# A graph network layer with attention: the last, partial tile of x and of the result moved as 112 rows and one row

## What was changed

EVEN is LAST rounded down to a multiple of 16, 112 here. The last tile of x is loaded by two transfers in place of one, the first of 112 rows, the second of one row, and the last tile of the result is stored in the same manner. Both transfers of each pair are issued by SyncE's queue, one right behind the other. The counts in the waits are raised to fit.

```diff
     LAST = N - (NT - 1) * P
+    EVEN = LAST // 16 * 16
@@ block.sync
-            sp.dma_start(xs[0:LAST, NT - 1, :], x_d[(NT - 1) * P:N, :]).then_inc(s_x, 16)
-            sp.wait_ge(s_x, 32)
+            sp.dma_start(xs[0:EVEN, NT - 1, :], x_d[(NT - 1) * P:(NT - 1) * P + EVEN, :]).then_inc(s_x, 16)
+            sp.dma_start(xs[EVEN:LAST, NT - 1, :], x_d[(NT - 1) * P + EVEN:N, :]).then_inc(s_x, 16)
+            sp.wait_ge(s_x, 48)
@@
             for it in range(NT):
-                rows = P if it < NT - 1 else LAST
+                rows = P if it < NT - 1 else EVEN
                 sp.wait_ge(s_fin, it + 1)
                 sp.dma_start(out_d[it * P:it * P + rows, :], ybuf[0:rows, it % 2, :]).then_inc(s_out[it % 2], 16)
-            sp.wait_ge(s_out[0], 16 * -(-NT // 2))
+            it = NT - 1
+            sp.dma_start(out_d[it * P + EVEN:N, :], ybuf[EVEN:LAST, it % 2, :]).then_inc(s_out[it % 2], 16)
+            sp.wait_ge(s_out[0], 16 * (-(-NT // 2) + 1))
             sp.wait_ge(s_out[1], 16 * (NT // 2))
@@ block.vector
                 if w == 0:
-                    dve.wait_ge(s_x, 32)
+                    dve.wait_ge(s_x, 48)
```

## The computation

```python
h = jnp.maximum(_layernorm(x, axis=-1), 0.0)
xr = jnp.einsum('nd,rde->rne', h, W_rel)            # 3 relations, 512 x 512 each
msg = xr[edge_type, src] + b_rel[edge_type]
agg = jax.ops.segment_sum(msg, dst, num_segments=625)
xs = jnp.einsum('nd,tde->tne', h, W_self)           # 3 node types
x = x + relu(xs[node_type, arange(625)] + b_self[node_type] + agg)

h = jnp.maximum(_layernorm(x, axis=-1), 0.0)
Q, K, V = jnp.split(h @ W_qkv.T + b_qkv, 3, axis=-1)   # 8 heads of 64
# attention of each receiver over its edges, softmax by segment
x = x + msg.reshape(625, 512) @ W_ff.T + b_ff          # the result, 625 x 512
```

## Where the time went without the edit

| | before |
|---|---|
| median of 3 runs | 356.4 us (356.36 to 357.42) |
| the profiled execution, its own time | 356.73 us |
| span of its profile | 354.9 us |
| busy time of TensorE | 310.8 us (88%) |
| busy time of VectorE | 218.2 us (61%) |
| busy time of ScalarE | 143.0 us (40%) |
| last piece of VectorE's work (L911) | starts 342.41 us, takes 0.69 us |
| last store issued (L340) | 343.13 us |
| mean granted clock | 0.962 |

### Profiler output for the unedited kernel

The page is one execution under the profiler, slowest core; times in us unless marked ns, Lnnn a source line. Parts: engine busy times, 40 slices in busy tenths (PEclk is TensorE's granted clock), DMA queues, the critical chain, the costliest instruction groups (busy, mean ns, idle before and its releaser), DMA issues.

```text
span 354.9 us, 7072 instructions
## 1 busy us (share of the span) xinstructions
PE 310.8 (88%) x2604; PEld 263.8 (74%) x2604; DVE 218.2 (61%) x493; ACT 143.0 (40%) x276; POOL 71.9 (20%) x90
## 2 busy tenths in 40 slices
PE   2428499989999999999899999999899999999940
PEld 1428388868887778867788789998788888888830
DVE  5595999999982333432536962876857575757210
ACT  1008232513022333243333451777765665746210
POOL 5002350550800501461001330320001010101010
PEclk9965899999999999999999999999999999999995
DMA  4061303030030210003330000000000000000000
GB/s 141 23 238 62 121 8 117 3 121 4 2 121 6 71 51 0 2 3 120 121 117 1 0 0 2 2 0 1 3 2 0 31 2 31 2 31 2 30 6 22
DMA packets 7303, 14.35 MB, mean 40 GB/s; under 512 B 598, under 2 KB 614, under 8 KB 7258
## 3 DMA queue, kind: packets, MB, share of 16 engines
q1 hardware_dynamic: 6900, 13.17, 11.1%
q10 hardware_dynamic: 358, 0.57, 0.5%
HBM read 12.46 MB, written 1.28 MB: 39 GB/s over the span
## 4 chain that ended last, share of the span: by engine, by line
PE 75%; DVE 9%; issue 5%; ACT 4%; DMA 2%; DVEq 1%; PEldq 1%; SPq 0%; POOL 0%; ACTq 0%
PE banks L1093 23%; PE banks L1039 8%; PE banks L1079 8%; PE banks L1170 7%; PE banks L1156 6%; PE banks L1145 6%; PE banks L957 5%; PE banks L1190 4%; DVE src_hot L706 2%; DMA raw<-in_L_gnn_W_qkv_dram 2%; PE banks L1180 1%; PE banks L1069 1%; PE banks L1056 1%; PE banks L1025 1%; ACT w_hl L440 1%
## 5 line engine op out<-in xcount | busy, mean ns | idle before, releaser
L706 DVE TENSOR_SCALAR src_hot<-iota,edge_keys 128x640 f16<-128x640 f16 x120 | 51.7, 484 | 0.0
L957 PE MATMUL banks<-dst_hot,src_hot 128*128 128x96 f16 x600 | 34.1, 223 | 18.5 <-DVEq L724 12.6
L373 POOL TENSOR_TENSOR w_hl<-raw,w_hl 128x512 fp32r<-128x512 f32 x24 | 32.0, 1359 | 83.1 <-ACT w_hl L440 83.1
L957 PEld LDWEIGHTS banks<-dst_hot,src_hot 128*128 128x128 f16 x600 | 31.7, 108 | 22.1 <-issue 21.6
L875 DVE CUSTOM_DVE_ANT_0 s_sb<-banks,mask_add 128x640 f32<-128x640 f32 x40 | 32.6, 822 | 22.2 <-PE banks L1145 22.1
L1093 PE MATMUL banks<-w_hl,hT 128*128 128x512 f32 x180 | 45.2, 400 | 0.0
L579 ACT ACTIVATE p_sb<-s_sb,neg_max 128x640 f32<-128x640 f32 x40 | 32.9, 823 | 17.3 <-DVE neg_max L875 17.3
L1093 PEld LDWEIGHTS banks<-w_hl,hT 128*128 128x128 f32 x180 | 32.8, 189 | 6.5
L1039 PE MATMUL banks<-adjT,h 128*128 128x320 f16 x240 | 33.8, 299 | 0.4 <-DVE zT_even L759 0.4
L449 ACT ACTIVATE adjT<-banks 128x480 f16<-128x480 f32 x20 | 11.3, 567 | 51.2 <-PE banks L971 51.2
L1039 PEld LDWEIGHTS banks<-adjT,h 128*128 128x128 f16 x240 | 23.0, 98 | 10.5 <-issue 1.0
(11 more groups left out here) (143 smaller groups left out, 474.8 us busy)
## 6 DMA issues: line engine op xcount, KB each, us to landing
raw<-in_L_gnn_W_self_dram SPq DMA_DIRECT2D x3, 1024.0 KB, 5.5
raw<-in_L_gnn_W_rel_dram SPq DMA_DIRECT2D x3, 1024.0 KB, 5.6
raw<-in_L_gnn_W_qkv_dram SPq DMA_DIRECT2D x3, 1024.0 KB, 5.5
xs<-in_x_dram SPq DMA_DIRECT2D x1, 1024.0 KB
raw<-in_L_gnn_W_ff_dram SPq DMA_DIRECT2D x1, 1024.0 KB, 5.5
out_dram<-ybuf SPq DMA_DIRECT2D x4, 256.0 KB, 2.0
bv_rows<-in_L_gnn_b_qkv_dram ACTq DMA_DIRECT2D x1, 256.0 KB
bff_rows<-in_L_gnn_b_ff_dram ACTq DMA_DIRECT2D x1, 256.0 KB
```

The source lines that it names most:

```text
L373: nc.gpsimd.tensor_tensor(w_hl[q % 2][:, 1, kt], raw[q % 2][:, kt], w_hl[q % 2][:, 0, kt].bitcast(F32), ALU.subtract).then_inc(s_wlo, 1)
L706: nc.vector.tensor_scalar(src_hot[:, par, k, :], iota[:, 0, :], edge_keys[:, 0, bass.ds(c + k, 1)], None, ALU.is_equal).then_inc(s_src[par ...
L957: ins = mm(banks[:, w % 2, jt * R * WIN:(jt + 1) * R * WIN], src_hot[:, par, k, jt * P:(jt + 1) * P], dst_hot[:, par, k, :], start=(first ...
```

## On the chip

Change in run time: -2.6%.

| | before | after |
|---|---|---|
| median | 356.91 us (356.36 to 357.70, 4 runs) | 347.49 us (347.00 to 348.79, 4 runs) |
| ratio | | 0.9739, 95% interval 0.9709 to 0.9769 |
| span of the profile | 354.9 us | 345.2 us |
| last piece of VectorE's work starts | 342.41 us | 341.82 us |
| busy time of TensorE | 310.8 us | 309.9 us |

The kernel became 9.4 us faster by the medians. The busy times hardly moved; what went is time at the end in which no engine worked.

The account below looks back on a forecast made before the run. The prediction took the kernel's end to be bound only by its last store, moved by one DMA engine. From 356.4 us it took off 9.0 us, giving 347.4 us, 8 times in 10 between 346.3 and 348.7 us.

Parts of the forecast that it names:

- What bound the end: End of kernel: nothing but the last store binds; issued at 343.1 us, SyncE waits 11.1 us while no engine works.
- Why one engine: Last store: 113 rows share no factor with 16, so one DMA engine moves all; 112 should spread as 128 do.
- The size: Last store: 11.1 us plus 0.25 us of issue becomes about 2.35 us, 9.0 us less.
- The single row: Second part of the last store: issued about 0.33 us after the 112 rows, needs about 2.0 us to land.
- the 113 rows at 26 GB/s: Last store before the change: 113 rows of 2 KB (231 KB) at 26 GB/s take 8.9 us.
- The load of x: Kernel start: SyncE's 13.8 us wait shrinks some 8 us, counted as nothing; VectorE's own order holds its read at 20.1 us.
- The other side: Last store: 112 rows stay on one engine, only added issues are paid, about 356.8 us; chance of slower 0.02.

## Review

### Why the prediction was right

**What bound the end.** The prediction said that nothing bounds the end of this kernel but its last store, which one DMA engine moved alone. That is the main cause, and it held: 9.1 of the 9.7 us between the two spans are that store's transfer, whose 112 rows now run on 16 engines where 113 rows ran on one. Before, SyncE waited 11.1 us for it, with a DMA share of 0.07 (one of 16 engines) and 26 GB/s for most of that time. After, it waits 1.5 us, with a share of 0.60 and 174 GB/s. From the store's issue to the end of the span it was 11.8 us and is 2.7 us. With the store alone split, the kernel took 347.8 us against 357.12 us (ratio 0.9741, interval 0.9721 to 0.9761), the whole gain of the change (0.9739).

**Why one engine.** The prediction read it off the number of rows: 113 shares no factor with 16. Split into 97 and 16 rows, with two transfers in flight, the store was still slow (a wait of 9.2 us, 26 GB/s), so 112 rows are not fast because there are two transfers or because there are fewer rows. Split into 110 and three rows it was fast (a wait of 1.9 us, a share of 0.61), though 110 shares only the factor 2 with 16. Beside one packet for each row, the 113 rows had one small packet, a full tile of 128 rows 16, and the pair of 112 rows and one 17, and the pair of 110 and three rows 14, which reads as one for each engine: 16 + 1 and 11 + 3. So the reason that the prediction gave, no common factor with 16, is too narrow, though it tells 113 from 112 rightly: what fits every count seen here is the largest divisor of the row count up to 16. 113 and 97 are prime, 110 has 11, 112 has 16. The Trainium skill says this on the page "DMA: Bandwidth & Descriptors", section "Why a DMA increments its semaphore by 16 and not by 1": a transfer runs on the largest number of engines up to 16 that divides the slowest dimension of both sides, so that 127 partitions give one engine. The runs here agree: a share of 0.07 at 97 and 113 rows, and at 110 rows a share of 0.61 and 11 small packets, where the rule gives 11 of 16 engines, or 0.69.

**The size.** The forecast was 11.1 us and the issue of 0.25 us turning into 2.35 us, a gain of 9.0 us; the store with its wait now takes 344.7 - 342.54 = 2.2 us (the second issue ends at 343.20 us and the wait is 1.5 us), so 9.2 us went. The medians differ by 9.4 us, and the time of 347.49 us lies 0.1 us from the 347.4 us of the forecast. That it is so close is partly luck: the kernel before took 356.4 us in the three runs from which the forecast started and 356.91 us with a fourth (357.12 us in 15 later runs), and the gain came out larger than 9.0 us by nearly as much. Two terms were a little off and changed nothing. The single row was given 2.0 us from issue to landing, read from full tiles; it took 1.8 us (issued at 342.91 us). And the 113 rows at 26 GB/s were put at 8.9 us, but the transfer moved for about ten, as its first three microseconds ran at 12 to 16 GB/s; the sum used the wait of 11.1 us and not this.

**The load of x.** The prediction counted nothing for it, though the wait for x would shrink by 8 us. It shrank by 8.3 us (13.8 to 5.5), and the first weights were issued at 9.1 us in place of 16.8 us, yet with the load alone split the kernel took 356.89 us against 357.12 us, ratio 0.9997 with an interval of 0.9987 to 1.0008. The reason given held as well: VectorE comes to its first read of x at 20.1 us by its own order of work, before and after, 3 us after even the slow load had landed. The same slow transfer stood at both places; it cost 9 us where nothing came after it, and nothing where the reader was late anyway.

**The other side.** That 112 rows would stay on one engine and cost two added issues, 356.8 us, did not come about.

### What to carry to other kernels

Look at how many DMA engines a transfer keeps busy, not only at its bytes: a share near 0.07 over several microseconds is one engine of 16, at 26 GB/s here. When the partial last tile has a row count whose largest divisor up to 16 is small, cut off a few rows so that the rest has a large one; 112 and 1 rows had landed 2.2 us after the first issue and 110 and 3 rows 2.5 us after it, where 113 rows took 11.4 us. Only where something waits for that transfer is it worth anything, which a look at its first reader tells, and the last store has the end of the kernel waiting for it.

### What was not expected

- 110 rows are as good as 112 to within 0.4 us of waiting (1.9 against 1.5 us), so a multiple of 16 isn't needed: by the small packets they run on 11 engines.
- With 97 rows first, the issue of the 16-row load right behind took 3.92 us, against 0.41 us for the one-row load behind 112 rows and 0.25 us for the three-row load behind 110. From the timelines of SyncE's queue, the kernel with 97 rows and then the kernel after:

```profile
3.04 3.92 SPq L323 DMA_DIRECT2D xs<-in_x_dram  x1
```

```profile
3.13 0.41 SPq L323 DMA_DIRECT2D xs<-in_x_dram  x1
```

  The 16-row store behind 97 rows took 0.74 us to issue, the one-row store 0.29 us. So a transfer on one engine may also hold up the queue that issues the next one; it was seen in one profile, and its cause was not looked into.
